# One VectorE operation earlier in a slot, and another PSUM bank for one output product

## The edit

In the third slot of a group (`j == 2`) VectorE does `low_x(g, j, 1)` ahead of `add_y` and no longer behind it. The first output product of a group is written to the bank `TB` in place of `VB`, and the wait of the next group's V product for that bank to be read is dropped.

```diff
-        OUT = (VB, SB, WB, YB)
+        OUT = (TB, SB, WB, YB)
...
                     if b - 1 < B:
                         low_h1(b - 1)
+                    if B_ and j == 2:
+                        low_x(g, j, 1)
                     if A:
                         add_y(b, b % G)
                     if C and j == 0:
 
                         dve.wait_ge(zt_mm, g)
                         ve.tensor_tensor(zg, zg, per_tile(SB[:]), ALU.add).then_inc(d_ok, 1)
-                    if B_:
+                    if B_ and j != 2:
                         low_x(g, j, 1)
                     if A:
                         mean_of_h1(b)
...
                         wait_turned(v)
-                        if j == 0:
-                            if C and not (isinstance(g, int) and g == 1):
-                                pe.wait_ge(o_ok, g * G - 2 * G + 1)
                         wait(pe, vlo_ok, v)
```

## The computation

```python
h = relu(layernorm(x))
x = x + einsum('sd,sbl->dbl', An, einsum('nbl,lo->nbo', h, adj)) + bias   # "Y": An from a top-k of similarities
h = relu(layernorm(x))
z_l, z_g, v = h @ W_lang.T, h @ W_grav.T, h @ W_V.T
A_l = relu(normalised z_l @ z_l.T) * not_eye
A_g = exp(-squared distances of z_g) * not_eye
K = w * row_stochastic_causal(A_l) + (1 - w) * row_stochastic_causal(A_g)
x = x + (K @ v) @ W_O.T
```

## Where the time went without the edit

| | before |
|---|---|
| time, median of 3 | 1087.48 us |
| the profiled execution's own time | 1086.99 us |
| its span in the trace | 1085.0 us |
| TensorE busy (PE) | 958.2 us, 88% |
| VectorE busy (DVE) | 794.9 us, 73% |
| ScalarE busy (ACT) | 606.3 us, 56% |
| GpSimd busy (POOL) | 235.0 us, 22% |
| mean granted TensorE clock | 0.961 |

### Profiler output for the unedited kernel

The page is one execution under the profiler, slowest core; times in us unless marked ns, Lnnn a source line. Parts: engine busy times, 40 slices in busy tenths (PEclk is TensorE's granted clock), DMA queues, the critical chain, the costliest instruction groups (busy, mean ns, idle before and its releaser), DMA issues.

```text
span 1085.0 us, 19123 instructions
## 1 busy us (share of the span) xinstructions
PE 958.2 (88%) x6752; PEld 538.9 (50%) x6772; DVE 794.9 (73%) x1701; ACT 606.3 (56%) x1047; POOL 235.0 (22%) x239
## 2 busy tenths in 40 slices
PE   3799898546779999999999999999999999999994
PEld 1355455323435555555555555555555555555552
DVE  6888866999755676777677776877777687777666
ACT  6677675997345554554555455555645555555421
POOL 2455554002211111112111111211111111111100
PEclk9999999767689999999999999999999999999996
DMA  7333620000021112222223222232322222322202
GB/s 255 111 104 117 250 101 1 1 1 0 1 49 21 23 35 62 59 64 64 79 59 78 69 59 64 60 83 60 64 70 73 59 65 65 77 62 52 83 1 78
DMA packets 98835, 72.62 MB, mean 67 GB/s; under 512 B 71989, under 2 KB 72117, under 8 KB 98741
## 3 DMA queue, kind: packets, MB, share of 16 engines
q1 hardware_dynamic: 98740, 71.39, 23.5%
HBM read 37.81 MB, written 16.78 MB: 50 GB/s over the span
## 4 chain that ended last, share of the span: by engine, by line
PE 55%; DVE 12%; issue 2%; ACT 1%; DMA 0%; DVEq 0%
PE bank L1278 18%; PE bank L1280 17%; PE bank L1279 17%; PE bank L1462 3%; DVE arena L1134 2%; DVE xr L1140 2%; ACT arena L748 1%; DVE arena L1143 1%; DVE arena L1228 1%; DVE arena L1216 1%; DVE arena L1161 1%; DVE arena L1229 1%; DVE arena L1213 1%; DVE xr L1251 0%; DVE arena L1224 0%
## 5 line engine op out<-in xcount | busy, mean ns | idle before, releaser
L422 POOL TENSOR_TENSOR arena<-arena 128x512 f16<-128x512 f32 x64 | 84.1, 1314 | 556.3 <-ACT arena L567 476.8
L1278 PE MATMUL bank<-arena 128*128 128x128 f16 (+2 forms) x832 | 195.0, 258 | 7.2 <-DVE arena L1134 4.3
L1279 PE MATMUL bank<-arena 128*128 128x128 f16 (+2 forms) x832 | 194.8, 258 | 0.0
L1280 PE MATMUL bank<-arena 128*128 128x128 f16 (+2 forms) x832 | 190.7, 258 | 0.0
L1134 DVE SCALAR_TENSOR_TENSOR arena<-bank,arena 128x512 f16<-128x512 f32 x128 | 88.1, 688 | 76.7 <-ACT arena L748 75.2
L748 ACT ACTIVATE arena<-bank 128x512 f16<-128x512 f32 x128 | 76.3, 596 | 120.5 <-PE bank L1280 120.4
L1278 PEld LDWEIGHTS bank<-arena 128*128 128x128 f16 x832 | 81.7, 98 | 53.6 <-issue 14.1
L1278 PE MATMUL bank<-wvo_hi,arena 128*128 128x512 f16 x256 | 97.0, 379 | 4.8 <-issue 4.5
L1279 PEld LDWEIGHTS bank<-arena 128*128 128x128 f16 x832 | 81.7, 98 | 36.1 <-issue 1.3
L706 ACT ACTIVATE arena<-bank 128x512 f16<-128x512 f32 x64 | 38.1, 596 | 109.4 <-PE bank L1280 109.4
L1280 PE MATMUL bank<-wvo_hi,arena 128*128 128x512 f16 x256 | 97.0, 379 | 0.0
(11 more groups left out here) (254 smaller groups left out, 2176.7 us busy)
## 6 DMA issues: line engine op xcount, KB each, us to landing
xr<-in_x SPq DMA_DIRECT2D x19, 1024.0 KB, 5.4
out_x<-xr SPq DMA_DIRECT2D x64, 256.0 KB, 3.1
xr<-in_x SPq DMA_DIRECT2D x48, 256.0 KB, 3.2
arena<-arena SPq DMA_TRANSPOSE x128, 2.5
xr<-in_x SPq DMA_DIRECT2D x2, 512.0 KB, 4.4
raw<-in_L_gnn_W_lang SPq DMA_DIRECT2D x1, 1024.0 KB, 7.9
raw<-in_L_gnn_W_grav SPq DMA_DIRECT2D x1, 1024.0 KB, 10.0
raw<-in_L_gnn_W_V SPq DMA_DIRECT2D x1, 1024.0 KB, 13.1
```

Source lines behind the costliest of these rows:

```text
L422: gp.tensor_tensor(h_lo[j % 2], hf[j % 2], h_hi[j % 2], ALU.subtract).then_inc(hlo_ok, 1)
L1278: mm(out_, lh, rh, start=start, stop=False, **kw)
L1279: mm(out_, lh, rl_, start=False, stop=False, **kw)
L1280: return mm(out_, ll, rh, start=False, stop=stop, **kw)
```

## A guess before measuring

The prediction took TensorE as the bound in the steady groups. The first gap (14.7 us) and the output gap (4 us) made 18.7 us, so 1069 us, range 1064 to 1077.

## Timing with the edit

Faster: a run takes 1.6% less time than it did.

The time fell from 1087.06 us to 1069.77 us (medians of four runs each). The ratio is 0.9841, 95% interval 0.9828 to 0.9853, so 17.3 us, between 16.0 and 18.7 us. The profiled execution took 1070.46 us, with a span of 1068.5 us.

What follows compares the result with a forecast made beforehand.

Steps and rivals of the forecast that it cites:

- the first gap: Third slot: TensorE's wait for the second X tile's low part; gain 1.05 us each in 14 groups, 14.7 us.
- the output gap: Group border: V product's wait for the first output to leave its bank; about 0.3 us in 14 groups, 4 us.
- a new wait ahead of the Y product: Before the Y product: TensorE, arriving earlier, may wait 0.1 us for the XW low part.
- a shift of 1.1 us: After the third slot's gap: TensorE comes about 1.1 us earlier to the Y product.
- the residual would lose nothing by standing second: Third slot, VectorE: residual starts 0.69 us later, but the low part fits into its GpSimd wait; statistics move little.
- The slower end that was named: GpSimd holds up the low part too, residual shifts over 1.2 us; about 1091 us; chance of slower 0.05.

## Afterwards

### Why the prediction was right, and where two of its sizes were off

The prediction gave 1069 us, range 1064 to 1077 us, and faster with a chance of 0.90. The time is 1069.77 us. Direction and mechanism held. Two terms of the sum were mis-sized in opposite directions, 3.1 us too much for the first gap and 2.5 us too little for the output gap, so it is partly luck that the total came so close.

- **The main cause.** TensorE is the engine that bounds the steady groups. In each of them it stood idle in the third slot until VectorE had taken the low part of the second X tile (`low_x(g, j, 1)`), because that operation was queued behind the residual add and its statistics, and once more at the group's border, where the V product waited for VectorE's read of the first output. Taken alone, moving the low part in front of the add shortened a group from 47.90 to 47.01 us and the kernel from 1087.18 to 1076.57 us. The other bank alone, with the wait dropped, shortened a group to 47.40 us and the kernel to 1082.44 us. Both together give 46.50 us a group, 1.40 us less, and 17.3 us in all: 0.89 + 0.50 = 1.39 us a group, so the parts add up by the group. The medians of the times add up less closely (10.6 + 4.7 = 15.3 us), with an interval of 3.2 to 7.1 us on the second.
- **The first gap, forecast at 1.05 us a group in 14 groups, 14.7 us.** It gave 0.89 us in 13 groups, 11.6 us. The wait view's 1.15 us is counted from the modelled end of the last matmul. By the starts in the kernel before, TensorE could go on at 586.50 us (last start 586.44, one every 0.06) and went on at 587.81: 1.31 us were lost. Against that stood a new wait ahead of the Y product (`an_hi`), forecast at 0.1 us and in truth 0.43 us: after the change TensorE had its transposes under way at 584.92, could have begun the Y product 0.44 us later, at 585.36, and began at 585.79, when the low part of the XW product was done. 1.31 - 0.43 = 0.88 us. The forecast set a shift of 1.1 us against the 1.00 us that lay before between the end of that low part (588.58) and the start of the Y product (589.58). The shift was 1.31 us, and 0.10 of the 1.00 us is no slack: so much passes from the low part's end to the product's start after the change too (585.69 to 585.79). With that low part taken ahead of the scaled mean, which waits 0.66 us for GpSimd, a group fell by a further 0.44 us, to 46.06 us, and the kernel to 1063.31 us. So the new wait is shown, not only argued. In the fifteenth group, the last with a residual in this slot, the gain was smaller, about 0.2 us: the wait shown as 0.85 us, 1.02 us by the starts, was gone, and one of 0.39 us for VectorE's next low part grew to 1.21 us.
- **The output gap, forecast at about 0.3 us in 14 groups, 4 us.** It gave 0.50 us in 13 groups, about 6.5 us. By the times it was worth 4.7 us (3.2 to 7.1) alone; beside the moved low part it was 7.1 us, as with the dropped wait put back alone the kernel took 1076.85 us and not 1069.77 us. The view's 0.35 us was taken for the loss; by the starts (596.75 possible, 597.26 real) it was 0.51 us. The reading of the code, that the gap was the V product's wait for the first output to leave its bank, held: with the output in the new bank but the wait put back, the gap returned, and the V product started 0.84 us behind VectorE's first read of an output, as before (0.85 us).
- **That the residual would lose nothing by standing second.** It held in the steady groups: the add started 0.60 us later against the `h1` low part ahead of it (0.69 us were forecast), and its record became 0.60 us shorter. It ended 0.55 us behind GpSimd's subtraction in both traces, and the low part of the XW product starts 4.34 us behind the start of the `h1` low part in both (587.89 - 583.55, 585.00 - 580.66). No run took GpSimd's work away, so that the add's wait is for GpSimd rests on the traces alone: in 13 groups of each kernel the add ends at this one distance, whether its record is 1.65 or 1.05 us long, and elsewhere it took 0.68 to 0.70 us. It did not hold in the first group of the stage, which the prediction left out. There VectorE is early, and the low part in front now waits 3.25 us for ScalarE and holds up the add; the wait ahead of the Y product, there before too, grew by 0.2 us once.
- **The slower end that was named**, GpSimd holding up the low part too, did not come: the low part took 0.69 us beside GpSimd's running subtraction. (Its time was given as 1091 us; by its own terms, 14 times 0.2 us, it is 1090 us.)

13 groups at 1.39 us, with 0.2 us more from the fifteenth and 0.2 us less from the first, make 18.1 us; 16.0 to 18.7 us were measured.

The Trainium skill, "Perfetto Trace Analysis", section "Tensor Engine Instruction (MATMUL, LD_WEIGHTS)", says that the profiler estimates the end of TensorE's instructions and does not observe it. The traces agree: matmuls whose records last 0.38 us start every 0.22 us, and those of 0.22 us every 0.06 us, so a gap counted from a record's end comes out 0.16 us too short.

### What to carry to other kernels

Where an engine's instructions run in order, look for the operation that the bound engine waits for and ask what stands in front of it that nobody waits for yet; before the move, check whether what is pushed back was waiting for something else in any case. Size a gap of TensorE from start to start, not from the idle time shown, and follow the order of the waiting engine one product further, since the next wait takes back part of the gain. A gap that the profile calls issue can be a semaphore: putting back the wait alone, with the bank changed, settled it here.

### What was not expected of the hardware

The same wait of TensorE of 2.32 us at the end of the first group was followed by full speed in one profile and by half speed in the other. Busy time and granted clock by stretch (length, busy us of each engine, PEclk, DMA share, GB/s), in the kernel before

```profile
355.00:360.00 5.00, 3.02 (x23) 1.78 (x24) 3.25 (x8) 2.27 (x4) 2.56 (x3) 1.00 0.08 16
360.00:365.00 5.00, 5.00 (x35) 2.90 (x34) 2.04 (x4) 2.49 (x4) 0.12 (x1) 1.00 0.00 0
```

and after:

```profile
355.00:360.00 5.00, 2.68 (x21) 1.76 (x18) 3.77 (x8) 3.10 (x6) 1.66 (x2) 0.79 0.15 30
360.00:365.00 5.00, 5.00 (x31) 2.48 (x29) 1.41 (x3) 1.49 (x3) 1.02 (x1) 0.87 0.00 0
```

In the 5 us ahead of these stretches the granted clock was 1.00 in both. Behind the wait, in the profile after, the 512-wide matmuls start every 0.43 us until about 361.2 us and every 0.22 us from there on: the lower of the two levels, 1.2 instead of 2.4 GHz. It cost about 1.5 us (from VectorE's first operation of the group to its first low part it took 5.19 us, against 3.66 us before). With the low part moved alone, the profile shows the half speed at this place too (0.85 and 0.81 in the two stretches); with the dropped wait put back, and with the XW low part taken earlier as well, it shows 1.00 in both. So the change does not bring it about every time, and what decides it stays open. Over the change's four runs time goes with the mean clock: 1068.52 us at 0.961 and 1071.04 us at 0.958 are the ends.
